# A decoder layer on one core: latent keys and values as fp32r parts, and a reordered expert stage with three buffers for up weights

### What is the reference?

```python
x = x + attn(layernorm(x))            # 32 query heads, 8 key heads of 8, causal
h = layernorm(x)                      # cross attention, 16 heads of 16, causal mask
k, v = split(ctx_512 @ Wkv_expand.T)  # latent context: (4, 256, 64) times (64, 512)
x = x + attend(h @ Wq.T, k, v) @ Wout.T
h = layernorm(x)                      # 8 experts of width 176, top 2, and one shared expert
gates = top2_renormalised(softmax(h @ gate_w.T))
routed = sum_e gates[:, e] * ((silu(h @ w_gate[e]) * (h @ w_up[e])) @ w_down[e])
shared = (silu(h @ sw_gate) * (h @ sw_up)) @ sw_down
out = x + routed + shared
```

### What was edited?

The latent keys and values: the data is loaded twice, onto 128 partitions, in place of once onto 64. ScalarE copies it into a high fp32r part (kept in the tile of the down weights until these are loaded), GpSimd subtracts for a low part, and ScalarE copies the high part over rows so that the stacked tile holds high and low of the same data on its two halves of partitions. Each product becomes two fp32r matmuls over 128 rows in place of one fp32 matmul over 64. These nine small operations sit in steps 12 to 17. In the expert stage, up weights get three buffers and are split one chunk further ahead; both engines split the down weights of a step before the up weights; the shared expert's full chunk comes first in each half of the tokens and its short one last; the second half of x is split in two pieces by batch, in steps 6 and 11 of the stage, where before it was one piece in step 10; the gates' arithmetic is cut into "top" and "gates_b", the latter one step later for the last two batches. The first batch's "v1" item moves from step 2 to step 5.

The core of the diff (renames, semaphores and the order of the gate spreads are left out):

```diff
@@ -62,9 +62,12 @@
 DOWN_LAG = 2
+X_SPLITS = ((-1, 0, 2), (6, 2, 3), (FC - 2, 3, 4))
 NHID = DOWN_LAG + 1
...
 LATE = P // 2
+UPS = 3
+CHUNKS = 2 * (FC - 2, *range(FC - 2), FC - 1)
 MISC = NBANK - 1
@@ -88,7 +91,7 @@
 V1_AT = (7, 14, 23)
-V1_FIRST_AT = (2, 1)
+V1_FIRST_AT = (5, 0)
 K2_AT = (19, 29, 34, 42)
@@ -119,6 +122,7 @@
 INIT_AT = 1
+LATENT_AT = (0, 12, 13, 15)
@@ -145,8 +149,14 @@
         self.gates_at = {}
+        self.router_at = {}
         self.hook(INIT_AT, "init")
+        self.hook(LATENT_AT[0], "latent")
+        for i in range(3):
+            self.hook(LATENT_AT[1] + i, "latent_high", i)
+            self.hook(LATENT_AT[2] + i, "latent_low", i)
+            self.hook(LATENT_AT[3] + i, "latent_stack", i)
         self.add(*V1_FIRST_AT, ("v1", 0))
@@ -202,7 +212,9 @@
                 self.late(s, "gates_a", b)
-                self.late(gates[0], "gates_b", b)
+                self.late(gates[0], "top", b)
+                self.late(gates[0] + (b >= 2), "gates_b", b)
+                self.router_at[b] = s
                 self.add(gates[1], 0, ("gates", b))
@@ -262,13 +274,18 @@
         down = sb("down", [P, FC, E])
+        latent_high = down[:, DOWN_CUT:FC - 1, :].rearrange("p c e -> p (c e)").bitcast(F32R)
         NQKV = E + 2 * G1 * D1
+
+        with ExitStack() as early_use:
+            early_use.enter_context(nc.sbuf_tensor("ahead_of_latent", [P, KC * NQKV], F32))
+            latent_pairs = early_use.enter_context(nc.sbuf_tensor("latent_pairs", [P, T + 2 * E], F32R))
+            wkv2 = latent_pairs[:, 0:2 * E]
+            ctx_T = latent_pairs[:, 2 * E:2 * E + T]
         shared = sb("shared", [P, 5 * 512])
         wqkv = shared[:, 0:KC * NQKV].rearrange("p (c n) -> p c n", c=KC)
-        latent = shared[0:LAT, KC * NQKV:KC * NQKV + T + 2 * E]
-        wkv2 = latent[:, 0:2 * E]
-        ctx_T = latent[:, 2 * E:2 * E + T]
+        latent = shared[:, KC * NQKV:KC * NQKV + T + 2 * E]
         silu = shared[:, 0:2 * 512].rearrange("p (c n) -> p c n", c=2)
@@ -287,7 +304,7 @@
             x_half = [sb_later(f"x_half{i}", [P, KC, T]) for i in range(2)]
-            up_half = [sb_later(f"up_half{i}", [P, 2, 2, KC, P]) for i in range(2)]
+            up_half = [sb_later(f"up_half{i}", [P, UPS, 2, KC, P]) for i in range(2)]
             down_half = [sb_later(f"down_half{i}", [P, 2, E]) for i in range(2)]
...
@@ -472,23 +494,27 @@
+        def late(n):
+
+            return CHUNKS[n] == FC - 1
+
         def up_views(n):
-            fc = n % FC
-            if fc == FC - 1:
-                return *(u[:, n % 2, 0, :, :].rearrange("p c (w r) -> p w c r", w=2)[:, :, :, 0:FL] for u in up_half), \
+            fc = CHUNKS[n]
+            if late(n):
+                return *(u[:, n % UPS, 0, :, :].rearrange("p c (w r) -> p w c r", w=2)[:, :, :, 0:FL] for u in up_half), \
                     up_s[:, :, :, P * fc:FT]
-            return *(u[:, n % 2, :, :, :] for u in up_half), up_s[:, :, :, P * fc:P * fc + P]
+            return *(u[:, n % UPS, :, :, :] for u in up_half), up_s[:, :, :, P * fc:P * fc + P]
...
-            return (s_g, c + 1) if c % FC == FC - 1 else (s_u, c + 1 - c // FC)
+            return (s_g, c + 1) if late(c) else (s_u, sum(not late(i) for i in range(c + 1)))
...
-            return slice(LATE, LATE + FL) if n % FC == FC - 1 else slice(0, P)
+            return slice(LATE, LATE + FL) if late(n) else slice(0, P)
         def down_views(n):
-            fc = n % FC
+            fc = CHUNKS[n]
             r = rows_of(n)
...
@@ -516,11 +542,21 @@
             mine = [x for i, x in enumerate(SPREAD_OVER) if x <= c and (i - SPREAD_OVER.index(c)) % SPREADS == 0]
-            return s_spread[SPREAD_OVER.index(c) % SPREADS], 16 * sum(len(experts_of(x % FC)) for x in mine)
+            return s_spread[SPREAD_OVER.index(c) % SPREADS], 16 * sum(len(experts_of(CHUNKS[x])) for x in mine)
+
+        def ups_at(c):
+
+            return {-1: range(1), 0: range(1, UPS)}.get(c, [n for n in (c + UPS - 1,) if UPS <= n < 2 * FC])
...
-            return {-1: 0, FC - 3: 1}.get(c)
+            return {at: i for i, (at, _, _) in enumerate(X_SPLITS)}.get(c)
+
+        def x_piece(i):
+
+            _, b0, b1 = X_SPLITS[i]
+            tok = slice(S * b0, S * b1)
+            return x_half[0][:, :, tok], x_half[1][:, :, tok], xnT[:, :, tok]
@@ -595,6 +631,9 @@
                 for what, *arg in line.chain.get(s, []):
+                    if what == "latent":
+                        for half in range(2):
+                            sp.dma_start(latent[LAT * half:LAT * half + LAT, :], w_latent).then_inc(s_latent, 16)
                     if what == "stack_q":
...
@@ -692,30 +731,37 @@
                 c = s - line.moe0
-                if -1 <= c < 2 * FC - 1:
-
-                    hi, lo, w = up_views(c + 1)
-                    pool.wait_ge(s_uphi, c + 2)
-                    if c >= 1:
-                        pool.wait_ge(*u_in_psum(c - 1))
-                    if c % FC == 1 and c > FC:
-
-                        pool.wait_ge(s_dnlo, c - 1)
-                    pool.tensor_tensor(lo, w, hi, ALU.subtract).then_inc(s_uplo, 1)
                 if 1 <= c <= 2 * FC:
...
                         pool.wait_ge(s_down, c - 2)
-                    if c % FC == 0:
-
-                        pool.wait_ge(s_uplo, min(c + 2, 2 * FC))
-                        pool.wait_ge(s_dnlo, c - 1)
+                    if late(c - 1):
+
+                        pool.wait_ge(s_uplo, min(c + UPS - 1, 2 * FC))
+                        if c >= 2:
+                            pool.wait_ge(s_dnlo, c - 1)
                     pool.tensor_tensor(lo, w, hi, ALU.subtract).then_inc(s_dnlo, 1)
+                for n in ups_at(c):
+                    hi, lo, w = up_views(n)
+                    pool.wait_ge(s_uphi, n + 1)
+                    if n >= UPS:
+                        pool.wait_ge(*u_in_psum(n - UPS))
+                    if c >= 1 and late(c - 1):
+
+                        pool.wait_ge(s_dnlo, c)
+                    pool.tensor_tensor(lo, w, hi, ALU.subtract).then_inc(s_uplo, 1)
                 for what, *arg in line.chain.get(s, []):
...
                         pad(*arg)
+                    if what == "latent_low":
+
+                        i, = arg
+                        cols = slice(512 * i, 512 * i + 512)
+                        dst = wkv2 if i == 0 else ctx_low[:, 512 * i - 512:512 * i]
+                        pool.wait_ge(s_lathi, i + 1)
+                        pool.tensor_tensor(dst, latent[:, cols], latent_high[:, cols].bitcast(F32), ALU.subtract)                            .then_inc(s_latlo, 1)
                     if what == "init":
@@ -809,7 +855,6 @@
                 if it[0] == "turn":
-                    act.dma_start(latent[:, :], w_latent).then_inc(s_latent, 16)
                     act.dma_start(w_small_s[:, :, :], w_small).then_inc(s_small, 16)
@@ -846,30 +891,32 @@
-                    hf = splits_x(c)
                     act.wait_ge(s_p2, 2 * len(GROUPS))
-                    act.wait_ge(*copied("turn", 2, 2 * hf + 1))
-                    hi, _, x_ = x_views(hf)
+                    act.wait_ge(*copied("turn", 2, X_SPLITS[splits_x(c)][2] - 1))
+                    hi, _, x_ = x_piece(splits_x(c))
                     copy(hi, x_).then_inc(s_xhi, 1)
-                if -1 <= c < 2 * FC - 1:
-                    hi, _, w = up_views(c + 1)
-                    if c == -1:
-                        act.wait_ge(s_moe, 16 * (N_WEIGHTS + 1))
-                    if c >= 1:
-                        act.wait_ge(*u_in_psum(c - 1))
-                        act.wait_ge(s_uplo, c)
-                    copy(hi, w).then_inc(s_uphi, 1)
                 if 1 <= c <= 2 * FC:
...
                     copy(hi, w).then_inc(s_dnhi, 1)
+                for n in ups_at(c):
+                    hi, _, w = up_views(n)
+                    if n == 0:
+                        act.wait_ge(s_moe, 16 * (N_WEIGHTS + 1))
+                    if n >= UPS:
+                        act.wait_ge(*u_in_psum(n - UPS))
+                        act.wait_ge(s_uplo, n - UPS + 1)
+                    elif late(n):
+                        for u in up_half:
+                            copy(u[:, n % UPS, 0, :, FL:LATE], up_s[:, 0, :, 0:LATE - FL])
+                    copy(hi, w).then_inc(s_uphi, 1)
                 if 0 <= c < 2 * FC:
...
                         act.wait_ge(s_hid, c - 1)
-                    act.activation(silu[rows_of(c), c % 2, :], ps[0:FL if c % FC == FC - 1 else P, c % 2, :], ACT.Silu).then_inc(s_silu, 1)
+                    act.activation(silu[rows_of(c), c % 2, :], ps[0:FL if late(c) else P, c % 2, :], ACT.Silu).then_inc(s_silu, 1)
                 if 0 <= c < 2 * FC:
@@ -886,9 +933,21 @@
                         else:
+                            act.wait_ge(s_latst, 3)
                             act.dma_start(down[:, DOWN_CUT:FC - 1, :], w_down[:, DOWN_CUT:FC - 1, :])\
...
```

(85 more changed lines are left out.)

### What does the profiler show before the change?

One profiled execution on the slowest core, in us unless ns is written; L12 is line 12 of the kernel. 1 busy time (PEld: TensorE's weight loads), 2 busy tenths in 40 slices (PEclk: granted clock), 3 DMA queues, 4 the chain that ended last, 5 costly groups with the idle time before them and its releaser, 6 DMA issues.

```text
span 377.4 us, 7008 instructions
## 1 busy us (share of the span) xinstructions
PE 350.4 (93%) x2519; PEld 258.3 (68%) x2519; DVE 234.3 (62%) x499; ACT 206.2 (55%) x408; POOL 155.5 (41%) x232
## 2 busy tenths in 40 slices
PE   7988999998999999999998979869989979999995
PEld 7654655554566556667676767658878858888885
DVE  6766556548685785665656946575875763654543
ACT  2523656755576576586434777645445745454441
POOL 4602536326247238253434344323444444445531
PEclk9998999999999999999999999999999989999999
DMA  4545063255622363905156000004211003332001
GB/s 156 160 83 118 6 83 103 80 185 73 85 92 47 42 85 54 118 6 78 28 67 85 3 7 2 3 2 140 57 56 57 0 0 92 107 88 76 8 0 56
DMA packets 12609, 24.42 MB, mean 65 GB/s; under 512 B 1664, under 2 KB 4144, under 8 KB 12576
## 3 DMA queue, kind: packets, MB, share of 16 engines
q1 hardware_dynamic: 11232, 17.73, 24.5%
q10 hardware_dynamic: 1344, 6.25, 5.2%
HBM read 13.26 MB, written 1.08 MB: 38 GB/s over the span
## 4 chain that ended last, share of the span: by engine, by line
PE 70%; issue 11%; DVE 7%; ACT 6%; POOL 3%; DMA 1%; POOLq 0%; DVEq 0%; ACTq 0%
PE ps L1149 43%; PE ps L1155 17%; PE ps L1230 3%; PE ps L1170 3%; PE ps L1337 2%; PE ps L1178 2%; POOL up_half L704 1%; DMA q_stack<-neg_T 1%; POOL down_half L714 1%; DVE neg_row L1045 1%; PE ps L1236 1%; DVE low L999 1%; DVE neg_row L1048 1%; ACT xnT L725 1%; ACT neg_T L725 1%
## 5 line engine op out<-in xcount | busy, mean ns | idle before, releaser
L691 POOL TENSOR_SCALAR_AFFINE_SELECT probs<-probs 128x512 f32<-128x512 f32 (+1 forms) x112 | 63.6, 578 | 105.7 <-ACT probs L838 83.3
L1155 PE MATMUL ps<-x_half,up_half 128*128 128x512 f32 (+1 forms) x300 | 75.6, 402 | 4.2 <-POOL up_half L704 4.2
L1149 PE MATMUL ps<-q_stack,k_heads 104*128 104x512 f32 (+2 forms) x224 | 68.1, 397 | 1.6 <-DMA q_stack<-neg_T 1.6
L1155 PEld LDWEIGHTS ps<-x_half,up_half 128*128 128x128 f32 (+1 forms) x300 | 55.8, 192 | 16.4 <-POOL up_half L704 5.0
L838 ACT ACTIVATE probs<-ps 128x1024 f32<-128x1024 f32 x48 | 49.2, 1025 | 29.9 <-PE ps L1149 29.8
L704 POOL TENSOR_TENSOR up_half<-up_s,up_half 128x512 fp32r<-128x512 f32 (+1 forms) x26 | 34.0, 1306 | 71.8 <-ACT up_half L725 71.8
L1149 PE MATMUL ps<-k_heads,q_stack 96*128 96x512 f32 (+1 forms) x160 | 60.9, 444 | 1.3 <-DVE neg_row L1045 0.8
L1045 DVE TENSOR_REDUCE neg_row<-ps 128x4 f32<-128x1024 f32 x32 | 39.2, 1224 | 31.2 <-PE ps L1149 31.2
L669 POOL TENSOR_SCALAR k_heads<-k_rep,head_mask 104x256 fp32r<-104x256 f32 (+1 forms) x48 | 33.4, 716 | 33.5 <-DVE k_rep L993 23.4
L725 ACT CAST hid_half<-shared 128x512 fp32r<-128x512 f32 (+1 forms) x26 | 16.1, 620 | 53.3 <-DVE shared L1126 48.5
L1149 PE MATMUL ps<-probs,v 128*32 128x256 f32 (+1 forms) x768 | 41.2, 331 | 2.2 <-ACT flat L725 1.9
(11 more groups left out here) (113 smaller groups left out, 486.7 us busy)
## 6 DMA issues: line engine op xcount, KB each, us to landing
q_stack<-high SPq DMA_DIRECT2D x14, 256.0 KB, 4.9
up_s<-in_w_up ACTq DMA_DIRECT2D x4, 792.0 KB, 4.2
k_rep<-high SPq DMA_DIRECT2D x8, 256.0 KB, 5.0
k_rep<-gates_rows SPq DMA_DIRECT2D x8, 256.0 KB, 3.6
q_stack<-low SPq DMA_DIRECT2D x7, 256.0 KB, 5.9
down<-in_w_down ACTq DMA_DIRECT2D x2, 768.0 KB, 4.1
res<-in_x SPq DMA_DIRECT2D x4, 256.0 KB, 4.6
k_rep<-low SPq DMA_DIRECT2D x4, 256.0 KB, 5.9
```

Source lines behind the costliest of these rows:

```text
L691: pool.affine_select(out=blk, in_=blk, compare_op=ALU.is_ge, fill=0.0, base=0, pattern=[[0, 512 // width], [1, P]], channel_multiplier=-1)\
L1149: return pe.matmul(dst, lhsT, rhs, start=start, stop=stop)
L1155: last = pe.matmul(dst, a, b, start=start and k == 0, stop=stop and k == len(todo) - 1, **more)
```

### What were the times without the change?

| | before |
|---|---|
| median of 3 runs | 374.35 us |
| lowest, highest | 373.9, 378.44 us |
| the profiled execution's own time | 379.13 us |
| its span | 377.4 us |
| mean granted TensorE clock | 0.985 |
| busy: TensorE, its weight loads | 350.4 us (93%), 258.3 us (68%) |
| busy: VectorE, ScalarE, GpSimd | 234.3, 206.2, 155.5 us |

### What was expected?

TensorE was taken to bound the kernel, busy nine tenths or more of nearly every slice. Latent work 3.5, expert-stage waits 3.5 and clock dip 0.5 sum to 7.5 us off 374.35: 367.0 us stated, range 361.5 to 371.5 us.

### Did it help?

The edit saved 1.5% of the run time.

| | before | after |
|---|---|---|
| median of 20 runs each, same chips | 380.55 us | 374.97 us |
| lowest, highest | 373.9, 388.93 us | 369.22, 380.65 us |
| ratio after/before | | 0.985, 95% interval 0.981 to 0.989 |
| profiled execution: own time, span, mean granted clock | 379.13, 377.4 us, 0.985 | 370.75, 369.0 us, 0.994 |

The change makes the kernel 1.5% faster. The first three runs of before gave 374.35 us; over 20 runs its median is 380.55 us. So the ratio, not the distance to 374.35, is the measure. Every ratio leaves out disturbed runs, those more than 1.5% above the fastest of their kernel.

What follows compares the result with a forecast made beforehand.

Steps and rivals of the forecast that it cites:

- The level: Whole kernel: the 7.5 us saving was taken off a starting time of 374.35 us, giving about 366.9 us, stated as 367.0.
- The latent products: Latent keys and values on TensorE: 32 fp32 matmuls, 9.1 us, become fp32r ones of about 4.2 us; 3.5 us counted.
- the discount of 1.4 us: Latent items: of 4.9 us less TensorE work only about 3.5 us counted, as VectorE and ScalarE also pace neighbouring steps.
- The copies and subtractions: Steps 12 to 17: six ScalarE copies and three GpSimd subtractions go to engines with idle time, costing nothing or a few tenths.
- The later v1 shifts a few tenths.: First batch's v1 item: moving it later, like the cut gates, shifts the time a few tenths either way.
- The expert stage, counted as 4.0 us: Expert stage: third buffer, earlier chunk splitting and smaller x pieces remove about 3.5 us of TensorE waits, the clock dip perhaps 0.5.
- The half microsecond set aside for this: Expert stage, slice of the long up-weights wait: removing the granted clock's dip there gives perhaps 0.5 us more.

### Why was the prediction wrong?

Forecast were 367.0 us and 7.5 us less than before, with a range of 361.5 to 371.5 us and even chances of more than 2% and of less. Measured were 374.97 us against 380.55 us: a ratio of 0.985 (0.981 to 0.989), 5.6 us less, within 2%. The gain is that of the latent products; the expert stage, from which 4.0 of the 7.5 us were to come, gave nothing but what goes with the clock.

- **The level.** The range was laid around 374.35 us, the median of three runs of before; twenty runs gave 380.55 us. This step alone puts 374.97 us outside the range. The forecast's ratio, 0.980, is also just outside the interval, so the gain was forecast too large as well.
- **The latent products, 4.9 us by the rows, counted as 3.5 us.** The mechanism held and the term was too small. Products of 256 columns took 0.12 us each in place of 0.53 us for an fp32 one, so two in place of one save 0.29 us, and each of the eight items, two products before and four after, shortened TensorE's sequence by 0.52 to 0.74 us, its edges included. All eight items fall between the 13th and the 37th group of heads, and from the large exponential of the one to that of the other the changed kernel gains 5.4 us on before, 5.3 us where only the latent products were changed, 0.2 us with the fp32 products put back. Nothing of it was lost to VectorE or ScalarE, so the discount of 1.4 us was wrong. This is the main cause of the measured outcome: with the latent products changed and the expert stage left as before the kernel took 374.8 us against 381.29 us, 5.6 us less at equal clock, of 6.0 us for the whole change. (With the fp32 products put back into the changed kernel the time was 374.77 us, as low; but its trace gains ahead of the 13th group, by the start told of below and the clock, and at equal clock it is 1.7 us less than before.)
- **The copies and subtractions "should cost nothing or a few tenths".** They took 0.3 us: between the 10th and the 13th group the lead over before shrinks from 1.99 to 1.71 us, and with only the latent products changed from 1.85 to 1.58 us. What cost was their input. Before, one load of it was issued at 8.04 us; the changed kernel issues two, on SyncE's queue from 20.07 us, 7 us ahead of the first small transfer of negated maxima, and they delayed TensorE's first second-pass matmul. With the two loads issued behind that transfer it started at 32.59 us in place of 34.05 us. That term of 1.5 us was missing.
- **"The later v1 shifts a few tenths."** The first batch's "v1" item, moved from step 2 to 5, took 1.9 us off the same start (34.41 to 32.48 us with the old latent load), because it stood on the way to the first transfer of maxima: that was issued at 29.02 us before and at 27.10 us after. The loads above gave most of it back, so in the changed kernel 0.4 us of it is seen (34.41 to 34.05 us). That a few tenths came out is luck, two terms of 1.5 and 1.9 us against each other.
- **The expert stage, counted as 4.0 us.** This step failed. It took the waits for up weights as time that would be won; 4.2 us of them did go, but 3.8 us of other waits came, and TensorE won next to nothing by it. Stage lengths with the stretches at lower clock taken off are 116.2 us before (118.0, less 1.5 for twelve matmuls that took 4.43 in place of 2.91 us and 0.3 at the entry) and 116.5 us after; with the fp32 products put back, and the same stage, it is 116.1 us, so a few tenths either way are not to be read. What the stage gained in the two profiles, 1.5 us, is the clock: behind the wait of 2.75 us the trace of before has those twelve slow matmuls (granted clock 0.50, the lower of the two levels, from 308.1 to 311 us); with the latent products alone changed, which keeps the wait, they are there too (4.60 us); no trace without that wait has them there. The half microsecond set aside for this was too small by one microsecond.
- **Why the waits came back.** TensorE needs 4.18 us for a chunk. Beside it runs a loop: ScalarE copies hidden rows, copies the weights and forms silu, VectorE forms two products from that, and the next copy of hidden rows waits for them. In the changed kernel:

```profile
274.76 0.62 ACT L771 CAST hid_half<-shared 128x512 fp32r<-128x512 f32 x1 [3.73 <-DVE shared L1194]
...
276.12 0.59 ACT L919 ACTIVATE shared<-ps 128x512 f32<-128x512 f32 x1
...
278.55 0.62 ACT L771 CAST hid_half<-shared 128x512 fp32r<-128x512 f32 x1 [1.84 <-DVE shared L1194]
```

From one copy to the next are 3.79 us where nothing else lies between, 5.28 us the next time, with a norm and a copy of x between, and 3.76 us in the trace of before. Gates, norms and residual additions of the last two batches come on top in the first half. Without the gates' product, one VectorE operation a chunk, the loop takes 2.70 us, all new waits went and the stage fell from 116.5 to 110.9 us. The long wait of before hung on the same loop: ScalarE copied the up weights behind x (1.05 us) and behind hidden rows that had waited 2.41 us for VectorE.

```profile
304.10 0.62 ACT L725 CAST hid_half<-shared 128x512 fp32r<-128x512 f32 x1 [2.41 <-DVE shared L1126]
...
305.58 0.61 ACT L725 CAST up_half<-up_s 128x512 fp32r<-128x512 f32 x1
```

The third buffer does its work (with two in the new order the stage takes 119.7 us). With two buffers the rest of the new order costs about 3.5 us (119.7 against 116.2); what it costs with three isn't shown.

What that rest is, was not isolated. One thing differs in the traces. GpSimd subtracts the down and the up weights back to back, now the down weights first, before the up weights first, and small VectorE operations, 0.16 us alone, are held until a subtraction ends. That happened before too (1.27 us from 275.43 us), but less often. The changed kernel, VectorE and then GpSimd:

```profile
265.58 0.15 DVE L239 TENSOR_TENSOR newton<-rstd 128x2 f32<-128x2 f32 x1
265.76 0.59 DVE L240 TENSOR_TENSOR newton<-newton,half_var 128x2 f32<-128x2 f32 x1
266.39 1.21 DVE L241 SCALAR_TENSOR_TENSOR rstd<-newton,rstd 128x2 f32<-128x2 f32 x1
```

```profile
265.58 0.76 POOL L744 TENSOR_TENSOR down_half<-down,down_half 128x256 fp32r<-128x256 f32 x1 [3.32 <-ACT down_half L771]
266.30 1.30 POOL L753 TENSOR_TENSOR up_half<-up_s,up_half 128x512 fp32r<-128x512 f32 x1
```

The two end at 266.35 and 267.60 us, the subtractions at 266.34 and 267.60 us. In the first half of the stage ten small operations are held for over half a microsecond after the change, five before, and the small ones' total is 14.3 us against 11.4 us. The Trainium skill, SBUF — State Buffer, section "Who interferes with whom", says that a VectorE instruction with two SBUF inputs contends with a GpSimd instruction that reads SBUF, and that whoever issues first blocks the other. The trace agrees: the operation of 265.76 us started behind the subtraction of 265.58 us and ended 0.01 us after it. That the order of the subtractions costs the stage anything stays an inference: no run turned that order alone, and without the gates' product nine small operations are still held so long while the waits are gone.

The clock isn't settled either. Its mean was 0.980 over 24 runs of before, 0.978 over 20 of the changed kernel and 0.979 over four with the latent products alone changed. It was 0.990 over ten runs with the fp32 products and the old load put back, and 0.994 over six with the two loads issued later. In the traces of the last two TensorE waits 0.5 and 0.6 us for the first small transfer, in all others 1.6 to 2.1 us, and three of those six (the trace of before among them) have a granted clock of 0.53 to 0.69 from 35 to 40 us, just behind that wait. So a shorter wait at that place goes with the higher clock, and one edit, the later loads, moved both; why three traces with the long wait have no such stretch stays open. The 1.5 us that the expert stage gained by the clock are what two traces show, not a mean over runs.

### What carries over to other kernels?

An fp32 product on TensorE's path is worth replacing by fp32r parts stacked over unused rows, and what it brings is read from the starts of the neighbours, not from the group's busy time (8.8 against 9.1 us here, while 5.4 us were won). A wait that names one engine is only the last of several: before counting on its removal, ask how much room the next loop has, here 3.8 us of ScalarE and VectorE beside 4.18 us of TensorE. A large load is better issued behind a small transfer that the critical engine waits for, here 1.5 us.

### What did the runs show of the hardware that was not expected?

- Two loads of 384 KB issued 7 us ahead of a small transfer delayed the matmul that needs it by 1.5 us: from the transfer's issue to that matmul 6.9 us (6.5 to 6.6 us in three other traces), 5.5 us with the loads issued behind it.
- Small VectorE operations of 0.16 us took up to 1.22 us, ending within 0.01 to 0.04 us of a GpSimd subtraction's end.
- The mean granted clock of one and the same program lay between 0.957 and 0.994 over twenty runs of the changed kernel (0.964 to 0.999 over 24 of before), and 0.01 of it went with 2.9 us. A difference of 1.5% needs the clock beside every time.
